# Second attention by pairs of heads: float32 scores on four row strips in place of stacked bf16 parts

### What is the reference?

```python
q = (x1 @ Wq).reshape(B, N, H, hd).transpose(0, 2, 1, 3)
k = (x1 @ Wk).reshape(B, N, H, hd).transpose(0, 2, 1, 3)
v = (x1 @ Wv).reshape(B, N, H, hd).transpose(0, 2, 1, 3)
scores = jnp.einsum('bhnd,bhmd->bhnm', q, k) / np.sqrt(hd).astype(np.float32)
scores = jnp.where(adjacency[None, None] > 0, scores, jnp.float32(-1000000000.0))
attn = jax.nn.softmax(scores, axis=-1)
o = jnp.einsum('bhnm,bhmd->bhnd', attn, v)
...
x2 = _layernorm(x1 + o, g2, be2)
m = jax.nn.gelu(x2 @ W1 + b1, approximate=False) @ W2 + b2
return _layernorm(x2 + m, g3, be3)
```

### What does the change do?

Queries and keys stay float32, in qk (128 features in the partitions). A copy with the two halves of the partitions exchanged, turned, is made by DMA from SBUF to SBUF. A unit's two halves of keys are multiplied on different strips of 32 rows, one from qk and one from turned, so the four matmuls of a pair of heads use four strips and four banks. All engines step by pairs of units: the second unit's transposes come in the next pair, the first of a pair waits until both exponentials of the last pair are done, VectorE copies out the first unit's transposes and ScalarE the second's. BESIDE is not changed.

```diff
 # Preparation, ScalarE: q and k stay float32 (the splits on VectorE and GpSimd are removed)
-                nc.scalar.activation(parts[:, 3 * "qk".index(s[0]), cols], bank, ACT.Copy).then_inc(hi_done, 1)
+                nc.scalar.activation(qk[:, par, "qk".index(s[0]), cols], bank, ACT.Copy).then_inc(qk_done, 1)
+                nc.scalar.wait_ge(qk_done, n * 4 + 2 * "qk".index(s[0]) + k + 1)
+                nc.scalar.sem_inc(aux_free, 1)
...
 # DMA queue
-                    hold(lo_done, n * 2 + k + 1)
-                    sp.dma_start(parts_dram[k].rearrange("a p n -> p a n"), parts[:, 3 * k:3 * k + 3, :]).then_inc(parts_out, 16)
-                    hold(parts_out, n * 32 + 16 * (k + 1))
-                    read_stack(k, par)
+                    hold(qk_done, n * 4 + 2 * k + 2)
+                    turn_heads(k, par)
...
+            def turn_heads(k, par):
+                for half in range(2):
+                    sp.dma_start(turned[2 * HD * half:2 * HD * (half + 1), par, k, :],
+                                 qk[2 * HD * (1 - half):2 * HD * (2 - half), par, k, :]).then_inc(stack_in, 16)
...
 # ScalarE
-                for u in range(UNITS):
-                    if bk != 0 or u >= 1:
-                        exp_unit(*late(bt, u, 1), par if u >= 1 else 1 - par)
+                for u in range(0, UNITS, 2):
+                    if bk != 0 or u >= 2:
+                        evac_lo(*late(bt, u, 1))
+                        evac_hi(*late(bt, u, 1))
+                    exp_unit(bt, u, par)
+                    exp_unit(bt, u + 1, par)
                     aside(0, u)
-                    if bk != 0 or u >= 2:
-                        if late(0, u, 2)[1] in LO_BY_SCALAR:
-                            evac_lo(*late(bt, u, 2))
-                        evac_hi(*late(bt, u, 2))
+                    aside(1, u)
                     found = quarters(u, COPY_AT)
                     if found and not (found[1] and bk == 0):
                         q, ago = found
                         copy_out(bt - ago, q, base(bt) + order.index("or1") + 1 if q == 0 and bk != 0 else None)
-                    aside(1, u)
+                    aside(0, u + 1)
+                    aside(1, u + 1)
...
 # VectorE
-                for u in range(UNITS):
+                for u in range(0, UNITS, 2):
                     low_unit(bt, u)
+                    low_unit(bt, u + 1)
                     aside(0, u)
-                    if (bk != 0 or u >= 2) and late(0, u, 2)[1] not in LO_BY_SCALAR:
-                        evac_lo(*late(bt, u, 2))
                     aside(1, u)
+                    evac_lo(bt, u)
+                    evac_hi(bt, u)
+                    aside(0, u + 1)
+                    aside(1, u + 1)
...
 # TensorE
-                    pe.wait_ge(exp_done, U - 1)
-                for stack, first in ((k1s, True), (k2s, False)):
-                    for k in range(2):
-                        ins = nc.tensor.matmul(scores[u % 2][:, HALF * k:HALF * (k + 1)], qs[:, par, h, P * i:P * (i + 1)],
-                                               stack[:, par, h, HALF * k:HALF * (k + 1)], start=first, stop=not first)
+                    pe.wait_ge(exp_done, U - u % 2)
+                for k, of in enumerate((qk, turned)):
+                    g = (h + 2 * k) % H * HD
+                    ins = nc.tensor.matmul(scores[u % 2][:, HALF * k:HALF * (k + 1)], of[g:g + HD, par, 0, P * i:P * (i + 1)],
+                                           of[g:g + HD, par, 1, HALF * k:HALF * (k + 1)], start=True, stop=True,
+                                           tile_position=(g, 0))
                 ins.then_inc(s_ready, 1)
...
-                for u in range(UNITS):
+                for u in range(0, UNITS, 2):
                     if u == 0:
-                        pe.wait_ge(stack_in, (bt + 1) * STACKED)
+                        pe.wait_ge(stack_in, (bt + 1) * TURNED)
                         if bk != 0:
                             pe.wait_ge(aux_free, base(bt))
                     scores_unit(bt, u, par)
+                    scores_unit(bt, u + 1, par)
+                    if bk != 0 or u >= 2:
+                        transpose_unit(*late(bt, u, 1))
                     aside(0, u)
-                    if bk != 0 or u >= 2:
-                        transpose_unit(*late(bt, u, 2))
+                    aside(1, u)
                     for half, at in enumerate(AV_AT):
                         found = quarters(u, at)
                         if found and not (found[1] and bk == 0):
                             q, ago = found
                             values_half(bt - ago, q, par if ago == 0 else 1 - par, half)
-                    aside(1, u)
+                    transpose_unit(bt, u)
+                    aside(0, u + 1)
+                    aside(1, u + 1)
```

More of the change, by code:

```diff
@@ L73, in build @@
     x1_dram = nc.dram_tensor("after_block1", (B, N, D), F32, kind="Internal").ap()
-    parts_dram = nc.dram_tensor("parts_of_q_and_k", (2, 3, D, N), BF16, kind="Internal").ap()
     kept_dram = nc.dram_tensor("x1_of_two_batches", (2, N, D), F32, kind="Internal").ap()
@@ L88, in build @@
                        b2=b2, g3=g3, be3=be3)
-        block1(nc, x, adj, W, b_lin, b, weights, x1_dram, parts_dram, kept_dram, banks, shared, prep)
-        block2(nc, x1_dram, parts_dram, kept_dram, out, banks, shared, prep)
+        block1(nc, x, adj, W, b_lin, b, weights, x1_dram, kept_dram, banks, shared, prep)
+        block2(nc, x1_dram, kept_dram, out, banks, shared, prep)
 def arrivals(bt, par):
@@ L131 @@
 AV_AT = (10, 12)
-LO_BY_SCALAR = (1, 9, 12, 14, 23, 25, 26, 27, 28, 29, 30, 31)
 COPY_AT = 12
-SLOTS = (((0, 0, 1, 2),), ((0, 2, 0, 0), (1, None, 1, 1)))
-STACKED = 16 * sum(part is not None for stacks in SLOTS for slots in stacks for part in slots)
+TURNED = 16 * 4
 NV = 5 + 2 + HC + 9
@@ L149 @@
 PREP_NAMES = (
[L150 to L153, removed]
+    "vrow", "hid", "h1x", "parts", "qk", "work", "fT", "wts", "w1_sb", "w2_sb", "b1_col", "vecs", "ln", "weights_in",
+    "x_in", "stack_in", "h1_done", "nmr_done", "ghi_done", "grem_done", "gmid_done", "glo_done",
+    "gb_done", "lng_applied", "lng_affine", "x1_done", "x1_kept", "qk_done", "res_done")
 def prep_views(work, vecs):
@@ L169, in prep_buffers @@
     h1x = sb("h1x", [P, T, D], F32)
-    parts = sb("parts", [P, 6, N], BF16)
+    parts = sb("parts", [P, 3, N], BF16)
+    qk = sb("qk", [P, 2, 2, N], F32)
     work = sb("work", [P, 2, N], F32)
@@ L181, in prep_buffers @@
     stack_in = sem("stack_in")
-    parts_out = sem("parts_out")
     h1_done = sem("h1_done")
@@ L193, in prep_buffers @@
     x1_kept = sem("x1_kept")
-    hi_done = sem("hi_done")
-    rem_done = sem("rem_done")
-    mid_done = sem("mid_done")
+    qk_done = sem("qk_done")
     res_done = sem("res_done")
-    lo_done = sem("lo_done")
     return dict(zip(PREP_NAMES, (
-        vrow, hid, h1x, parts, work, fT, wts, w1_sb, w2_sb, b1_col, vecs, ln, weights_in, x_in, stack_in,
-        parts_out, h1_done, nmr_done, ghi_done, grem_done, gmid_done, glo_done, gb_done, lng_applied,
-        lng_affine, x1_done, x1_kept, hi_done, rem_done, mid_done, res_done, lo_done)))
+        vrow, hid, h1x, parts, qk, work, fT, wts, w1_sb, w2_sb, b1_col, vecs, ln, weights_in, x_in, stack_in,
+        h1_done, nmr_done, ghi_done, grem_done, gmid_done, glo_done, gb_done, lng_applied,
+        lng_affine, x1_done, x1_kept, qk_done, res_done)))
 def one(dram, n):
@@ L217, in __init__ @@
         neg_half, adjT, two_over_lam, ident = (shared[k] for k in ("neg_half", "adjT", "two_over_lam", "ident"))
-        (vrow, hid, h1x, parts, work, fT, wts, w1_sb, w2_sb, b1_col, vecs, ln, weights_in, x_in, stack_in,
-         parts_out, h1_done, nmr_done, ghi_done, grem_done, gmid_done, glo_done, gb_done, lng_applied,
-         lng_affine, x1_done, x1_kept, hi_done, rem_done, mid_done, res_done, lo_done) = (
+        (vrow, hid, h1x, parts, qk, work, fT, wts, w1_sb, w2_sb, b1_col, vecs, ln, weights_in, x_in, stack_in,
+         h1_done, nmr_done, ghi_done, grem_done, gmid_done, glo_done, gb_done, lng_applied,
+         lng_affine, x1_done, x1_kept, qk_done, res_done) = (
             prep[k] for k in PREP_NAMES)
@@ L250, in pool_step @@
         def pool_step(s, n, par):
-            if isinstance(n, int) and n == 0 and s in ("lng_apply1", "q1", "k1"):
+            if isinstance(n, int) and n == 0 and s == "lng_apply1":
                 return
@@ L260, in pool_step @@
                 hold(ghi_done, n * 1 + 1)
-                if not isinstance(n, int) or n > 0:
-                    hold(lo_done, n * 2)
                 nc.gpsimd.tensor_tensor(rem, flat(gf), parts[:, 0, :], ALU.subtract).then_inc(grem_done, 1)
@@ L275, in pool_step @@
                 nc.gpsimd.tensor_tensor(gf, gf, rows_b("be1"), ALU.add).then_inc(lng_affine, 1)
[L276 to L283, removed]
         def act_step(s, n, par, value):
@@ L357, in dve_step @@
```

(76 more changed lines are left out.)

### What does the profiler show before the change?

One profiled execution on the slowest core, in us unless ns is written; L12 is line 12 of the kernel. 1 busy time (PEld: TensorE's weight loads), 2 busy tenths in 40 slices (PEclk: granted clock), 3 DMA queues, 4 the chain that ended last, 5 costly groups with the idle time before them and its releaser, 6 DMA issues.

```text
span 1430.6 us, 28588 instructions
## 1 busy us (share of the span) xinstructions
PE 1237.8 (87%) x10162; PEld 824.6 (58%) x10162; DVE 912.8 (64%) x2046; ACT 825.2 (58%) x1468; POOL 458.5 (32%) x434
## 2 busy tenths in 40 slices
PE   4799999999945998998998899899799979988953
PEld 2556655656623655765765575576467657556642
DVE  5767776667444565676676577567576756757552
ACT  3454545554214567476676657757575765766741
POOL 3333333333221131334234143333434323431121
PEclk9899999999977999999999899999899999999986
DMA  6001111001033024016005102501600330150011
GB/s 184 16 1 31 30 29 29 5 25 30 16 95 75 2 81 90 1 31 170 1 17 143 44 2 67 134 1 31 171 1 2 114 86 2 52 134 1 16 30 30
DMA packets 81746, 72.22 MB, mean 50 GB/s; under 512 B 3408, under 2 KB 63184, under 8 KB 81616
## 3 DMA queue, kind: packets, MB, share of 16 engines
q1 hardware_dynamic: 81616, 70.53, 18.4%
HBM read 45.35 MB, written 25.17 MB: 49 GB/s over the span
## 4 chain that ended last, share of the span: by engine, by line
PE 61%; DVE 11%; ACT 8%; DMA 7%; issue 7%; POOL 4%; SPq 1%; ACTq 0%; DVEq 0%; POOLq 0%
PE banks L1698 9%; PE banks L1710 8%; PE banks L1133 8%; PE banks L1110 7%; PE banks L424 6%; DMA k2s<-parts_of_q_and_k 5%; PE banks L1725 4%; PE banks L1121 4%; PE banks L412 3%; PE banks L1686 2%; DVE banks L1615 2%; DMA parts_of_q_and_k<-parts 2%; PE banks L456 2%; PE banks L405 2%; ACT prob L1487 2%
## 5 line engine op out<-in xcount | busy, mean ns | idle before, releaser
L1615 DVE CUSTOM_DVE_ANT_0 banks<-banks,off 128x1024 f32<-128x1024 f32 x256 | 314.3, 1228 | 217.3 <-PE banks L1698 212.0
L1487 ACT ACTIVATE prob<-banks,ntop 128x1024 f32<-128x1024 f32 x256 | 285.3, 1114 | 61.5 <-DVE ntop L1615 45.2
L1710 PE MATMUL banks<-ident,prob 128*128 128x128 f32 x2048 | 273.4, 278 | 17.9 <-ACT pt L1497 9.6
L1710 PEld LDWEIGHTS banks<-ident,prob 128*128 128x128 f32 x2048 | 240.9, 144 | 74.9 <-issue 48.7
L1698 PE MATMUL banks<-k1s,qs 128*128 128x512 bf16 x512 | 160.2, 396 | 66.6 <-DMA k2s<-parts_of_q_and_k 46.3
L1508 ACT ACTIVATE pt<-banks 128x512 f32<-128x512 f32 x256 | 152.5, 596 | 73.3 <-PE banks L1710 70.5
L1698 PE MATMUL banks<-k2s,qs 128*128 128x512 bf16 x512 | 158.5, 392 | 0.0
L1110 PE MATMUL banks<-hT 128*128 128x512 f32 x256 | 126.1, 617 | 5.3 <-ACT prob L804 3.8
L804 ACT ACTIVATE prob<-banks,nmax 128x1024 f32<-128x1024 f32 x64 | 71.3, 1114 | 101.2 <-DVE nmax L923 101.2
L1725 PE MATMUL banks<-pt,vrow 128*32 128x256 f32 x2048 | 123.6, 382 | 0.8 <-ACT pt L1497 0.8
L1133 PE MATMUL banks<-pt,hrow 128*128 128x512 f32 x256 | 119.9, 593 | 0.7 <-DVE pt L933 0.7
(11 more groups left out here) (156 smaller groups left out, 1820.1 us busy)
## 6 DMA issues: line engine op xcount, KB each, us to landing
parts_of_q_and_k<-parts SPq DMA_DIRECT2D x16, 768.0 KB, 3.6
qs<-parts_of_q_and_k SPq DMA_DIRECT2D x32, 256.0 KB, 4.3
k1s<-parts_of_q_and_k SPq DMA_DIRECT2D x32, 256.0 KB, 5.0
k2s<-parts_of_q_and_k SPq DMA_DIRECT2D x24, 256.0 KB, 7.3
xin<-in_x SPq DMA_DIRECT2D x8, 512.0 KB, 4.5
pt<-in_adj SPq DMA_DIRECT2D x8, 512.0 KB, 10.5
after_block<-xn SPq DMA_DIRECT2D x8, 512.0 KB, 3.5
h1x<-after_block SPq DMA_DIRECT2D x8, 512.0 KB, 9.6
```

The lines of the kernel that those rows point to most:

```text
L1487: nc.scalar.activation(prob[:, u % 2, :], scores[u % 2], ACT.Exp, bias=ntop[:, u:u + 1], scale=-1.0, accum_out=den[:, par, u:u + 1]).then_ ...
L1615: nc.vector.tensor_tensor_reduce(scores[u % 2], scores[u % 2], off[:, u // H, :], -SCALE, 3.0e38, ALU.add, ALU.min, ntop[:, u:u + 1]).then ...
L1710: ins = nc.tensor.transpose(banks[:, BANK_T + half, P * q:P * (q + 1)], prob[:, u % 2, P * t:P * (t + 1)], ident[:, :])
```

### How long did it take before?

| | |
|---|---|
| median time | 1435.59 us (1432.65 to 1435.62) |
| profiled execution, its span | 1432.34 us, 1430.6 us |
| TensorE busy | 1237.8 us, 87% |
| VectorE busy | 912.8 us, 64% |
| ScalarE busy | 825.2 us, 58% |
| TensorE in the chain that ended last | 61% |
| score matmuls waiting for DMA k2s | 46.3 us |

### What did the forecast say?

TensorE was taken to bound the kernel, busy 108.7 of 116.5 us a batch. By pairs, 81 + 45 - 18 + 15 = 123 us, 6.5 more a batch, about 50 in all, less 10 at the start: 1475 us, between 1385 and 1560.

### Did it help?

The edit cost 9.9% of the run time.

The changed kernel takes 1577.72 us (median; 1572.37 to 1579.82), the kernel before took 1434.97 us beside it: ratio 1.0992, 95% interval 1.0968 to 1.1016, so some 142 us slower. The profiled execution has a span of 1576.6 us.

The account below looks back on a forecast made before the run.

Parts of the forecast that it names:

- The closed loop: Quiet pair: scores 0.95, two minima of 1.37, one exponential of 1.3 and handovers make about 5.1 us, against 4.16 before.
- The wait for the stacked parts: At each batch's start: the 5.4 us DMA wait for k2s should vanish, as q and k no longer pass through DRAM.
- the start of the stage: Second attention's start: 10 us less in the whole execution.
- The scores: On TensorE: with row strips side by side, a pair's scores with weights take perhaps 0.95 us, in place of 2.1.
- the sum of side work: Other TensorE work beside the units: some 50 us a batch, less the 5 of DMA wait, added to 81 for pairs.
- let 18 be hidden and add 15 of new waits: Per batch: gaps in pairs hide 18 us of side work; side-bank steps waiting for ScalarE's two exponentials add waits, 15 in all.
- The stretch of 116.5 us: One batch of the second attention before the change, with TensorE busy for 108.7 us; the forecast's starting point.
- The freed time: Over 18 us of TensorE a batch, expected not to arrive; if side work fits the gaps, near 1360 us; faster 0.28.

### Why the direction was right and the size wrong

**Main cause.** The kernel became slower because every engine goes by pairs of units, not because of the new scores. With the new float32 scores in the old order by units the kernel took 1422.0 us, against 1577.7 us by pairs and about 1435 us before; with the old bf16 scores by pairs it took 1698.6 us. More than half of the 156 us between the two orders is one detail, ScalarE's order: with the side steps of a pair's first unit (steps beside the units that prepare the next batch or finish the last, through one PSUM bank) put between its two exponentials in place of behind both, the kernel took 1497.3 us, 80 us less.

**The closed loop: right.** The prediction put a quiet pair, with hardly a side step beside it, at 5.1 us by scores, two minima and one exponential, against 4.16 for two units. It lasted 5.10 us. The chain is there: the scores took 1.14 us in place of 0.95, the two minima with their reads 2.48 in place of 2.74, so two small errors cancelled, and the second exponential ended at 549.31 us, just before the next scores at 549.37. But a second chain, which the prediction didn't have, ends with it: the first minimum, the first exponential, then the transposes of that unit, up to 549.36, ahead of the scores in TensorE's order. That fits that letting each unit's scores wait for their own exponential alone gained nothing (1583.8 us): the second chain was left, and a quiet pair still took 4.9 us.

**The wait for the stacked parts and the start of the stage: right.** The 5.4 us a batch vanished; what is left is one wait of 8.0 us for the turned copy in the whole execution. The first row minimum of the stage came 11.9 us earlier (431.17 in place of 443.08), where 10 was forecast.

**The scores: half right, and in part by luck.** All four strips do run at once, but a pair took 1.14 us, not 0.95, and in one batch TensorE's time on scores fell from 34.4 to 21.0 us, 13 less where 18 were forecast. The prediction took 0.5 us for the matmuls from 256 rows of value matmuls in 15.5 us. But the kernel issues only 128 of these in a batch, each of which stands in the trace as two passes, so the same rows give 0.48 us for four strips of 256 columns and 0.97 for a pair's scores. The 0.95 came near this only by what it added for weights.

**The step that failed** is the sum of side work. To 16 quiet pairs, 81 us a batch, the prediction added 45 us of other TensorE work, of which it would "let 18 be hidden and add 15 of new waits", and came to 123 us a batch. Measured were 142.4 us on average, 61 on top of 16 pairs at 5.1, not 42. One thing shown to be sized too low is the wait of the side steps for both exponentials: with a pair's first side steps put between them, the six middle batches took 130.9 us, 11.5 less. Part of these 11.5 us is the clock, which had no place in the sum. In one such place a wait of 2.52 us stood before matmuls that took 2.08 us, and after the move one of 1.43 us before the same matmuls at 1.16 us, with 0.60 and 1.00 of the full clock granted around them. Not every wait of that length did this. Over the second stage the granted clock was 0.89 after the change, 0.95 before, and 0.93 with the side steps moved. Over the whole execution TensorE was then busy for 38 us less with the same instructions (1216.1 against 1254.1 us), so of the 80 us that came back some 42 are shorter idle time of TensorE and 38 shorter busy time.

One reading in that sum was wrong as well, but hardly moved it. The stretch of 116.5 us that it starts from begins when the wait for the stacked parts is over, so the 5.4 us of that wait could not be taken off. Counted with all 50 us of side work the sum is 128 us, against 120.5 before from one batch's first minimum to the next: some 7 us more a batch, where the prediction has 6.5. Measured were 21.9 more.

**The freed time.** With the side steps moved, the order by pairs still loses 75 us to the order by units. The windows of one batch with them moved, all instructions and then scores alone:

```profile
1071.55:1199.90 128.35, 103.38 (x970) 70.28 (x970) 84.75 (x196) 73.56 (x131) 36.13 (x25) 0.97 0.09 24
```

```profile
1071.55:1199.90 128.35, 18.58 (x128) 5.20 (x128) 0.97 0.09 24
```

A batch by units, with the same operands, took 116.0 us, of which TensorE was idle for 1.7, with 36.1 on scores. By pairs TensorE saves 17.5 us on scores, but stands idle for 25.0 and takes 6.6 more for the rest, with 0.97 of the clock granted in place of 1.00: -17.5 + 23.3 + 6.6 = 12.4 us more a batch (11.6 on the average of the six middle batches, 130.9 against 119.3). The longest waits that the trace names for TensorE in this batch (us in all, times, longest):

```profile
PE banks L1666 <- ACT prob L1435: 9.0, 7, 1.9
PE banks L1641 <- ACT hid L1427: 2.2, 1, 2.2
PE banks L1633 <- ACT fT L1415: 1.9, 1, 1.9
PE banks L375 <- ACT fT L284: 1.9, 1, 1.9
...
```

They are transposes that wait for the exponential of their own pair, 9.0 us, and single side steps that wait for ScalarE, 13.9 us with the smaller ones that are not shown. How the 75 us divide between these stays open. Putting the last side steps behind the next scores changed nothing (1494.3 us), and moving the transposes of both units into the next pair made a new wait for the copies out of the shared banks (1602.4 us), so it doesn't tell. No run changed the split of the copies out of PSUM between VectorE and ScalarE alone, which the order by pairs also brought.

### What carries over to other kernels?

Work that the full engine saves is worth something only if its order has other work ready to fill the time; merging two steps of a software pipeline into one takes away the work that stood between them. When a loop is regrouped, the side steps that were placed for the old loop have to be placed anew on every engine: an engine busy for half the time, as ScalarE here, can still set the end, if it serves a shared buffer behind its own long steps. Test a change of operands and a change of order apart, as here one gained 0.85% and the other lost 18%.

### What was not expected of the hardware?

A float32 matmul of 32 rows by 512 columns shows as two passes (0.69 and 0.59 us, 0.53 apart), and two strips take as long as four: 762.95 to 764.08 us for one unit in the order by units, 544.28 to 545.42 for a pair. The value matmuls show as two passes too (16 of them as 32 rows of the trace), and counting a pass as a matmul halves an estimate: four column strips of 256 columns take 0.48 us, not 0.24.

The transposes' first weight load starts only as the scores on strips end (550.44 us, with the last score ending at 550.51), while behind the bf16 scores of the kernel before it started 0.37 us before their end (901.85 and 902.22). The Trainium skill says that a change of the tiling mode drains the engine ("TensorEngine Tiling (Array Packing)", section "Key Properties"); the trace is in line with it, and no run here isolates it.
